# Causal linear attention with sums by ones, values by parts and unread products between stages

### What does this kernel compute?

```python
x = x + mla(ln(x)); x = x + ffn(ln(x)); x = x + delta(ln(x)); x = x + ffn(ln(x))
x = x + _L1_attn_a_ref(ln(x)); x = x + moe(ln(x)); x = x + soft(ln(x)); x = x + moe(ln(x))

def _fastmax_causal_p1(q, k, v):
    qn = max over tokens of |q|; kn = max over tokens of |k|      # one number per head
    q, k = q / qn, k / kn
    kv = cumsum(k[..., :, None] * v[..., None, :], axis=2)
    num = cumsum(v, axis=2) + einsum('bhnd,bhnde->bhne', q, kv)
    den = arange(1, n + 1) + einsum('bhnd,bhnd->bhn', q, cumsum(k, axis=2))
    return num / den[..., None]
```

### Which lines change?

The denominators are summed by products with 64 columns of ones, one for each head, so that they stand in banks 4 and 5 already repeated over the head's 64 rows. VectorE adds the count in two instructions and takes the reciprocal of 128x1024. The repeating products, ScalarE's copy of them and the unit and selecting matrices go. The values are computed by parts (three fp32r passes) from value weights split beforehand. In the preparation the norms of one side are taken for all tiles before those of the other, the running sum is taken in four parts, the fold's order is changed, and the third expert weight gets its own buffer and is split at the end of the loop. Unread products (`fill`: n float32 products of 512 columns into a bank that nothing reads) are put in five places; the old branch for k == 4 was never reached.

```diff
@@ ln_tensor
                 after_group(g)
-                if k == 4:
-                    fill(pe, 3 if g == G - 1 else 2, bank[4])
+                if k == 2 and g < G - 1:
+                    fill(pe, 2, bank[4])
+                if k == 6 and g == 2:
+                    fill(pe, 4, bank[4])
@@ mla_tensor
                 scores(n)
+                if n == 1:
+                    fill(pe, 2, bank[7])
@@ cla_gpsimd
+            pool.wait_ge(c_wvd, 1)
+            pool.tensor_tensor(c_wvr[:, 1], c_wvT.rearrange("p h d -> p (h d)"), c_wvr[:, 0].bitcast(F32), ALU.subtract
+                               ).then_inc(c_wvd, 1)
             pool.wait_ge(c_norm, 3)
             pool.tensor_tensor(c_r[0:2 * NH, 1:2], c_r[0:2 * NH, 0:1], mhalf[0:2 * NH, 0:1], ALU.pow).then_inc(c_norm, 1)
-            split_low(pool, 2)
-            pool.wait_ge(c_norm, 7)
             for t in range(T):
...
+            split_low(pool, 2)
@@ cla_scalar
-                if n in (12, 18, 31):
-                    split_high(act, (12, 18, 31).index(n))
+                if n == 22:
+                    act.wait_ge(later_load, LATER)
+                    act.activation(c_wvr[:, 0], c_wvT.rearrange("p h d -> p (h d)"), ACT.Copy).then_inc(c_wvd, 1)
+                if n in (12, 18):
+                    split_high(act, (12, 18).index(n))
...
-                if t:
-                    act.wait_ge(c_rpm, t)
-                    act.activation(c_rep.rearrange("p (a j) n -> p a (j n)", a=2), pair[2][:, :, :], ACT.Copy
-                                   ).then_inc(c_rpc, 1)
...
+                if t == T - 1:
+                    split_high(act, 2)
@@ cla_vector
-            dve.tensor_tensor_scan(c_cum, xnT[:, XO:XO + S], c_zero, 0.0, ALU.add, ALU.add).then_inc(c_norm, 1)
-            dve.wait_ge(g_split, 3)
-            dve.memset(c_kv, 0.0)
+            def running_sum(g):
+                if g:
+                    dve.wait_ge(c_cumd, g)
+                dve.tensor_tensor_scan(c_cum[:, NB * g:NB * (g + 1)], xnT[:, xcol(g)], c_zero[:, 0:NB],
+                                       c_cum[:, NB * g - 1:NB * g] if g else 0.0, ALU.add, ALU.add).then_inc(c_cumd, 1)
+            running_sum(0)
...
-                dve.wait_ge(c_dm, t + 1)
-                c(dve.scalar_tensor_tensor(c_den[:, 0], bank[4][:, 0:P], float(P * t), c_cnt, ALU.add, ALU.add))
-                dve.reciprocal(c_den[:, 1], c_den[:, 0]).then_inc(c_rdd, 1)
                 if t < T - 1:
                     for i in range(4):
...
+                            dve.tensor_tensor(c_kv[:, hs, :], own, c_kv[:, hs, :], ALU.add).then_inc(c_kvd, 1)
...
+                dve.wait_ge(c_dm, t + 1)
+                for a in range(2):
+                    dve.scalar_tensor_tensor(c_rep[:, a].rearrange("p (j n) -> p j n", j=4),
+                                             bank[4 + a].rearrange("p (j n) -> p j n", j=4), float(P * t),
+                                             c_cnt.unsqueeze(1).broadcast_to([P, 4, P]), ALU.add, ALU.add
+                                             ).then_inc(c_rdd, 1)
+                dve.wait_ge(c_rdd, 2 * t + 2)
+                dve.reciprocal(c_rep, c_rep).then_inc(c_rcd, 1)
@@ cla_tensor
             ln_group_tensor(pe, 4, 0)
+            fill(pe, 2, bank[4])
             ln_group_tensor(pe, 4, 1)
+            fill(pe, 2, bank[4])
             pe.wait_ge(c_wlo, 2)
             for n in range(2 * T):
-                t, side = divmod(n, 2)
+                side, t = divmod(n, T)
...
             pe.matmul(bank[4][:, 128:128 + 2 * NH], c_ones[0:2 * NH, :], c_diag[0:2 * NH, :]).then_inc(c_norm, 1)
+            fill(pe, 3, bank[7])
...
-            def repeat(t):
-                pe.wait_ge(c_rdd, t + 1)
...
-                for q in range(NH // 4):
-                    for a in range(2):
-                        rows, j = slice(CD * a, CD * (a + 1)), 4 * a + q
-                        ins = pe.matmul(bank[4 + a][:, P * q:P * (q + 1)], c_sel[rows, j], c_den[rows, 1],
-                                        tile_position=(CD * a, 0))
-                ins.then_inc(c_rpm, 1)
+            def sums(t):
...
+                for j in range(NH // 2):
+                    if j % 2 == 0:
+                        pe.wait_ge(c_zd, 4 * t + j // 2 + 1)
+                    for i in range(2):
+                        ins = pe.matmul(bank[4 + j // 4][CD * i:CD * (i + 1), P * (j % 4):P * (j % 4 + 1)],
+                                        c_ones[:, 0:CD], c_z[:, 2 * j + i, :], tile_position=(0, CD * i))
+                ins.then_inc(c_dm, 1)
...
                 for a in range(2):
-                    ins = pe.matmul(pair[2][:, a, :], xnT[:, xtile(t)], c_wvT[:, 8 * a:8 * (a + 1), :])
+                    if t:
+                        pe.wait_ge(c_rdd, 2 * (t - 1) + a + 1)
+                    for q, (v, w) in enumerate(PARTS):
+                        ins = pe.matmul(bank[4 + a], xr[:, v, P * t:P * (t + 1)], c_wvr[:, w, NB * a:NB * (a + 1)],
+                                        start=(q == 0), stop=(q == 2))
                 ins.then_inc(c_vm, 1)
...
-                pe.wait_ge(c_zd, 4 * t + 4)
-                for j in range(4):
-                    for i in range(4):
-                        ins = pe.matmul(bank[4][32 * i:32 * (i + 1), 0:P], c_unit[:, j, :], c_z[:, 4 * i + j, :],
-                                        start=(j == 0), stop=(j == 3), tile_position=(0, 32 * i))
-                ins.then_inc(c_dm, 1)
+                if t == 0:
+                    ends_of_chunks()
+                sums(t)
@@ moe_sync, first expert stage
                     sp.wait_ge(x_ready, 20)
+                    sp.wait_ge(g_split, 3)
@@ moe_tensor, first expert stage
                             pe.wait_ge(c_vhd, T)
+                            pe.wait_ge(g_split, 3)
```

More of the change, by code:

```diff
@@ L1430, in program @@
         qk_load = sem("qk_load")
-        g_stage = [sem(f"g_stage{i}") for i in range(2)]
+        g_stage = [sem(f"g_stage{i}") for i in range(3)]
         g_split = sem("g_split")
@@ L1446, in later_weights @@
             for j in range(3):
-                if j == 2:
-                    sp.wait_ge(g_split, 1)
                 source = I["G_w13"][:, j].rearrange("p e h -> p (e h)") if j < 2 else I["G_w2"].rearrange("p e a n -> p (e a n)")
-                sp.dma_start(g_raw[:, j % 2, :], source).then_inc(g_stage[j % 2], 16)
+                sp.dma_start(raw_of(j), source).then_inc(g_stage[j], 16)
         LATER = 128
@@ L1464, in program @@
         c_ch = arena.take(NH)
-        c_ones = arena.take(P)
         c_mask = arena.take(P)
-        c_cnt = arena.take(P)
+        arena.at += 2 * P
         c_cnti = arena.take(P, dtype=I32)
         c_cum = arena.take(S)
[L1470 to L1477, removed]
+        c_zero = arena.take(NB)
+        arena.at -= NB
+        c_rep = arena.take(2, NB)
+        g_raw2 = arena.take(NX * GI)
         raw_words = arena.at
@@ L1487, in program @@
         work_words = arena.at
+        arena.at = c_wnat_words + (13 * T + G) * NE + 8 * T + 4 * G * NE + G * P
+        c_vs = arena.take(NH // 2, T)
+        c_ones = arena.take(P)
+        c_cnt = arena.take(P)
         arena.at = raw_words
@@ L1494, in program @@
             c_wr.append(rounded.take(2, NH * CD))
+        rounded.at = 4 * S + 2 * NX * GI
+        c_wvr = rounded.take(2, NH * CD)
         rounded.at = XR_WORDS
@@ L1503, in program @@
         c_norm = sem("c_norm")
+        c_cumd = sem("c_cumd")
+        c_wvd = sem("c_wvd")
+        c_rcd = sem("c_rcd")
         c_am = sem("c_am")
@@ L1521, in program @@
         c_rdd = sem("c_rdd")
-        c_rpm = sem("c_rpm")
-        c_rpc = sem("c_rpc")
         c_out = sem("c_out")
@@ L1527, in program @@
         g_whi = sem("g_whi")
+        raw_of = lambda j: g_raw[:, j] if j < 2 else g_raw2
         def split_high(act, j):
-            act.wait_ge(g_stage[j % 2], 16 * (j // 2 + 1))
-            act.activation(g_w[j], g_raw[:, j % 2, :], ACT.Copy).then_inc(g_whi, 1)
+            act.wait_ge(g_stage[j], 16)
+            act.activation(g_w[j], raw_of(j), ACT.Copy).then_inc(g_whi, 1)
         def split_low(pool, j):
             pool.wait_ge(g_whi, j + 1)
-            pool.tensor_tensor(g_wlo[j], g_raw[:, j % 2, :], g_w[j].bitcast(F32), ALU.subtract).then_inc(g_split, 1)
+            pool.tensor_tensor(g_wlo[j], raw_of(j), g_w[j].bitcast(F32), ALU.subtract).then_inc(g_split, 1)
+        A_ORDER = (2, 3, 0, 1)
         def cla_gpsimd(pool):
@@ L1541, in cla_gpsimd @@
             pool.memset(c_mask, 1.0)
[L1542 to L1546, removed]
             pool.iota(c_cnti, [[1, P]], base=1, channel_multiplier=0).then_inc(c_consts, 1)
@@ L1550, in cla_gpsimd @@
             pool.affine_select(out=c_mask, in_=c_mask, compare_op=ALU.is_ge, fill=0.0, base=0,
-                               pattern=[[1, P]], channel_multiplier=-1)
-            for j in range(4):
-                ins = pool.memset(c_unit[:, j, j:j + 1], 1.0)
```

(92 more changed lines are left out.)

### What did one profiled run look like?

One profiled execution on the slowest core, in us unless ns is written; L12 is line 12 of the kernel. 1 busy time (PEld: TensorE's weight loads), 2 busy tenths in 40 slices (PEclk: granted clock), 3 DMA queues, 4 the chain that ended last, 5 costly groups with the idle time before them and its releaser, 6 DMA issues.

```text
span 1319.8 us, 22554 instructions
## 1 busy us (share of the span) xinstructions
PE 1229.4 (93%) x8536; PEld 871.9 (66%) x8538; DVE 908.6 (69%) x2134; ACT 717.8 (54%) x1091; POOL 522.8 (40%) x538
## 2 busy tenths in 40 slices
PE   7999998999897979799999999899997999999998
PEld 4222222233477678688888888778775899987886
DVE  6788788778657768765657576576664566676665
ACT  4888998988532238333332333455554444465554
POOL 5122156557644236333322333355653000055554
PEclk9899999899998989799999999999998999999999
DMA  3043734000100022000000000131000000112200
GB/s 77 25 75 66 122 69 62 1 2 0 42 1 1 1 90 85 1 1 2 1 2 1 2 2 2 65 129 51 14 1 0 1 1 1 65 46 84 79 2 17
DMA packets 18734, 42.56 MB, mean 32 GB/s; under 512 B 4353, under 2 KB 9697, under 8 KB 17121
## 3 DMA queue, kind: packets, MB, share of 16 engines
q1 hardware_dynamic: 17776, 40.90, 12.2%
q10 hardware_dynamic: 848, 0.21, 0.1%
HBM read 35.20 MB, written 5.90 MB: 31 GB/s over the span
## 4 chain that ended last, share of the span: by engine, by line
PE 72%; DVE 14%; ACT 7%; issue 4%; POOL 3%; POOLq 0%; ACTq 0%; DVEq 0%
PE pair L1993 12%; PE pair L2154 6%; PE pair L711 5%; PE pair L1791 5%; ACT arena L471 4%; PE pair L2360 4%; PE pair L696 4%; PE pair L1825 4%; PE pair L2333 3%; PE pair L1759 3%; PE pair L1867 2%; PE pair L1813 2%; PE pair L1850 2%; PE pair L1855 2%; PE pair L1831 2%
## 5 line engine op out<-in xcount | busy, mean ns | idle before, releaser
L471 ACT ACTIVATE arena<-pair 128x1024 f32<-128x1024 f32 (+3 forms) x320 | 260.8, 928 | 36.7 <-PE pair L696 36.2
L576 DVE TENSOR_SCALAR arena<-arena 128x1024 f32<-128x1024 f32 (+3 forms) x320 | 209.1, 681 | 50.3 <-ACT arena L471 46.7
L1993 PE MATMUL pair<-rounded 128*128 128x512 f32 x864 | 222.1, 393 | 0.0
L2064 POOL TENSOR_TENSOR arena<-arena 128x512 f32<-128x512 f32 x128 | 165.5, 1294 | 129.0 <-ACT arena L2003 128.9
L1993 PEld LDWEIGHTS pair<-rounded 128*128 128x128 f32 x864 | 161.3, 189 | 34.1 <-ACT arena L2003 0.4
L2020 DVE TENSOR_TENSOR pair<-pair,arena 128x512 f32<-128x512 f32 x144 | 100.4, 698 | 93.7 <-POOL arena L2064 89.5
L711 PE MATMUL pair<-arena 128*9 128x512 f32 (+3 forms) x1280 | 152.6, 550 | 10.4 <-DVE arena L576 5.0
L696 PEld LDWEIGHTS pair<-rounded 36*128 36x128 f32 x640 | 53.8, 192 | 137.8 <-ACT arena L471 96.2
L1573 POOL TENSOR_TENSOR arena<-arena 128x512 f32<-128x512 f32 x64 | 80.2, 1288 | 157.8 <-ACT rounded L1609 149.8
L696 PE MATMUL pair<-rounded 36*128 36x512 f32 (+1 forms) x640 | 126.5, 459 | 13.4 <-DVE rounded L565 4.6
L2003 ACT ACTIVATE arena<-pair 128x512 f32<-128x512 f32 x144 | 86.0, 597 | 95.4 <-PE pair L1993 94.7
(11 more groups left out here) (366 smaller groups left out, 2213.1 us busy)
## 6 DMA issues: line engine op xcount, KB each, us to landing
arena<-combine SPq DMA_DIRECT2D x32, 512.0 KB, 5.5
rounded<-split_parts SPq DMA_DIRECT2D x36, 192.0 KB
arena<-in_G_w SPq DMA_DIRECT2D x3, 1152.0 KB, 11.8
split_parts<-rounded SPq DMA_DIRECT2D x8, 384.0 KB, 3.6
split_parts<-rounded SPq DMA_DIRECT2D x8, 192.0 KB, 2.2
x<-in_x SPq DMA_DIRECT2D x4, 256.0 KB, 3.7
arena<-in_C_wqkT SPq DMA_DIRECT2D x1, 1024.0 KB, 4.7
arena<-in_C_wnat SPq DMA_DIRECT2D x1, 1024.0 KB, 4.8
```

Source lines behind the costliest of these rows:

```text
L471: act.activation(pring[:, r % 6, :, c:NB], home[m][:, :, c:NB], ACT.Exp, scale=float(1.0 / np.sqrt(np.float32(DQK)))).then_inc(a_exp, 1)
L576: dve.tensor_scalar(pring[:, r, :, c:NB], pring[:, r, :, c:NB], 1.0 / top, top, ALU.max, ALU.min).then_inc(a_clip, 1)
L1993: ins = pe.matmul(bank[mm % 2] if a == 0 else bank[2 + mm % 4], source[:, GI * e + P * i:GI * e + P * (i + 1)], xr[:, v, NB * b:NB * (b + ...
L2064: pool.tensor_tensor(g_s[:, mm % 3, :], g_s[:, mm % 3, :], weights_of(rep, b)[:, e - 1, :], ALU.mult).then_inc(g_sw, 1)
```

### What were the times without the change?

| what | value |
|---|---|
| median of 3 runs | 1320.66 us (1319.58 to 1326.6) |
| profiled execution, its time / span | 1321.54 us / 1319.8 us |
| TensorE busy | 1229.4 us, 93% of the span |
| VectorE / ScalarE / GpSimd busy | 908.6 / 717.8 / 522.8 us |
| mean granted TensorE clock | 0.973 |
| from 570 to 600 us: PE, DVE busy; granted clock | 30.00, 17.04 us; 1.00 |
| from 540 to 570 us: PE, DVE busy; granted clock | 24.04, 20.92 us; 0.84 |
| VectorE's remainders (L1689), masked scores (L1701) | 691, 682 ns each, four of each a step |
| VectorE's state update (L1727) | 400 ns each, four a step |
| the scan (L1662), 128x2048 | 4.41 us |

### Faster or slower?

Slower: a run takes 7.3% more time than it did.

The changed kernel takes 1419.38 us (median of 4 runs, 1413.87 to 1424.5) where the kernel before takes 1320.58 us (1319.58 to 1326.6) in the same comparison: the ratio is 1.0734, with a 95% interval of 1.0705 to 1.0763. It is slower by 99 us. The profiled execution has a span of 1418.5 us against 1319.8 us, 98.7 us more, and a mean granted clock of 0.955 against 0.973. One execution further down, of the kernel with the pause filled, was slow (2518.55 us) and is left out of its comparison.

A forecast was written before the change was run, and what follows sets the result against it. The prediction took TensorE to bound the loop before the change and VectorE's round, with the large reciprocal, after it. 1320.7 + 73 + 5 - 10 = 1389 us, and 1400 us with part of the clock's loss; range 1370 to 1440.

The forecast's parts named there:

- TensorE's own work falls by 0.5 us a step: Causal linear attention's loop: repeats and grouped sums go, values get cheaper, sixteen sums add 1.82 us; TensorE's step about 17.2 us.
- The reciprocal costs 6.55 us: VectorE in the loop: 1,024 instead of 128 elements a partition, at 6.25 ns for each one more, take 6.55 us.
- VectorE's round becomes the bound, 22.6 us a step: Loop: remainder, TensorE's products, additions and reciprocal in turn take 22.6 us a step, of which TensorE waits over 5.
- TensorE falls to the lower clock after each pause: Loop: pauses may lower TensorE's clock, adding 2 to 3 us a step, up to 40 us; half a chance on some.
- Pauses of 4.9 us in each of 15 steps, 73 us at full clock: Loop: each of 15 steps takes 4.9 us more because of VectorE's round, 73 us together.
- The running sum in four parts: The 4.4 us scan is cut in four, counted within the savings of together about 10 us.
- Some 5 us at the end: End of the loop: the output waits for the last reciprocal, some 5 us more.
- About 10 us less elsewhere: Diagonal no longer beside GpSimd's 5 us subtraction, scan cut in four, unread products perhaps keeping the clock up: about 10 us less.

### Why was the prediction right in its direction and cause, and 19 us short in size?

The main cause of the 99 us is one instruction. The change has VectorE take the reciprocal of 128x1024 instead of 128x128 in every tile of causal linear attention; it takes 6.55 us instead of 0.95 us, and stands in program order ahead of the remainders on which the scores wait. With only 128 of the 1,024 elements inverted, and everything else of the change in place, the kernel took 1301.81 us instead of 1419.38 us; with a copy of the same 1,024 elements in its place 1300.60 us. The kernel before took 1321.95 us beside these two, so the rest of the change is a gain of about 20 us, which the one instruction turns into a loss.

**TensorE's own work falls by 0.5 us a step: right.** Without the large reciprocal a step took 17.18 us against 17.73 us, 0.55 us less. The sums by ones took 1.75 us (1.82 forecast) and the values by parts 1.38 us (1.48 forecast).

**The reciprocal costs 6.55 us: right to the hundredth.** It was read from two small ones, 178 ns for 4 elements and 953 ns for 128. A copy of as many elements took 0.69 us, so the price is the division's. The Trainium skill, VectorE: DVE Perf Modes, section "First, the fixed hardware budget", says that the reciprocal is an iterative divide on the first two slices of the pipe, with a repeat count of eight. By that rule it should cost several times a simple operation on each element; the trace agrees, with 6.25 ns an element against 0.69 us / 1,024 = 0.67 ns for the copy.

**VectorE's round becomes the bound, 22.6 us a step: right.** The round is the circle of waits from one tile's remainders over TensorE's products and the reciprocal to the next tile's remainders. With the clock's part taken out, by five unread products in each pause, one step took 22.32 us and the mean of 13 steps was 22.6 us. That VectorE had 5.73 us of idle time in the same step did not help, since the reciprocal can't start before the sums are in and nothing behind it starts before it ends. Its place in the chain is not all: over the 14 steps from the second tile's scores to the last tile's VectorE was busy 245.0 us, 17.5 us a step, where it was busy 11.1 us a step before, and TensorE's own step is 17.2 us. So even a better place for the reciprocal, which no run here tried, would leave VectorE about as loaded as TensorE.

**TensorE falls to the lower clock after each pause: right in kind, too small in the sum. This term is nearly all of the 19 us.** The forecast allowed 2 to 3 us a step, "up to 40 us", at half a chance, and put 11 us into its number. The scores ran at a granted clock of 0.63 and took 4.6 us instead of 2.95 us, after 5.27 us of idle time. With the pause filled they ran at 1.00 and took 3.02 us. The Trainium skill, TensorE: Matmul & The Clock Gate, section "HAM oscillation — how this bites in real kernels", describes a kernel whose wait before each tile throttles the array again every time; this trace shows the same pattern, with 0.63 in the scores behind a pause. The clock cost 1.9 us a step on average, 26 us over 14 steps (one of them took 25.0 us, with scores of 5.49 us), and the last tile's scores lost 1.6 us more (4.55 us against 2.95 us before).

Another 3.0 us of clock were lost in the first step, ahead of the first large reciprocal, so they do not hang on it. After idle stretches of 1.11 and 0.80 us the granted clock fell there to 0.50 (554.5 to 558.5 us). In the kernel with the small reciprocal, whose code is the same up to there, it stayed at 1.00 after the same stretches. The chains of waits, first with the 128x1024 reciprocal, then with the small one (L1669 are parts of the running sum, L1805 the products of their last columns, L1833 the sums by ones):

```profile
548.17 1.20 DVE arena L1669
549.40 1.29 DVE arena L1669
550.72 1.29 DVE arena L1669
552.05 2.40 PE pair L1805 x16
554.82 3.68 PE pair L1833 x32
```

```profile
557.98 1.97 PE pair L1805 x16
560.31 1.97 PE pair L1833 x32
```

Together the clock cost about 31 us, 20 us more than the 11 us of the forecast.

**Pauses of 4.9 us in each of 15 steps, 73 us at full clock: 3 us too much.** At full clock 14 steps cost 4.6 us more each, 64.6 us. In the first step the pause added 5.5 us (from the second tile's projection to its scores 9.0 us, against 3.5 us with the small reciprocal). That is 70 us.

**The running sum in four parts, counted as a gain only: this step failed, by 3 us.** It moved three parts, 1.2 to 1.3 us each, and the products of the last columns from ahead of the first scores into the first step, where the sums wait for them. From the first scores to the second tile's scores it took 15.4 us before and 18.2 us with the small reciprocal, at full clock in both, so 2.8 us are lost to work of the first step that the reciprocal does not touch. That it is this work is read from the chain above; no run took it out alone. That the 3 us missed here and the 3 us too much in the pauses cancel is luck.

**Some 5 us at the end: right.** It cost 6.2 us, of which 1.6 us are the clock counted above.

**About 10 us less elsewhere: right, with part of it in doubt.** The first scores come 9.4 us earlier, 7.5 us of that between the last product of the norms and the first scores (21.1 us before, 13.6 us after). The factors' diagonal, 5.00 us before beside GpSimd's subtraction, took 0.24 us. The other 1.9 us lie ahead of that, where four traces of the same code start the products of the norms anywhere from 480.3 to 491.8 us, so they show nothing. The unread products are worth 5.5 us by the medians (1424.87 us without them, with overlapping intervals), of which 3.3 us lie ahead of the softmax attention's first scores.

The sum by stages is 1319.8 - 9.4 + 11.3 + 90.5 + 6.2 + 0.1 = 1418.5 us, the span of the profile. By causes it is 70 us of pauses, 31 us of clock, 3 us of work moved into the first step and 4.6 us at the end, less 9.4 us: about 99 us.

### What carries over to other kernels?

Before a small operation is widened to spare a repeat or a copy, price it per element from two of its sizes in the trace: repeating the finished reciprocal cost 1.09 us on a full TensorE, inverting the repeated sums cost 5.6 us more on VectorE. Ask next what stands behind the instruction in program order, because idle time ahead of it doesn't pay for its length; and add it to the engine's load, which here rose from 11.1 to 17.5 us a step beside TensorE's 17.2 us. A pause of TensorE of this length cost more than itself here, since the work behind it ran at the lower clock: 4.6 us a step for the pause and 1.9 us for the clock.

### What did the runs show of the hardware?

A copy of 128x1024 float32 from SBUF to SBUF took 0.69 us on VectorE, where additions of 128x512 from PSUM took 0.68 us each; I had expected 1 to 1.4 us. The reciprocal showed no gain from its greater width: 953 ns for 128 elements and 6,553 ns for 1,024 are 6.25 ns for each one more, the same as from 4 to 128. The granted clock stood at 1.00 throughout the 5.2 us pause in the window of the profile and at 0.63 in the 4.6 us of work behind it, so the drop shows beside the work and not beside the pause that precedes it. The clock can also differ between executions in the same code: in the first tile's step, behind the same short idle stretches, the sums by ones took 3.68 us at 0.50 in the changed kernel's trace and 1.97 us at 1.00 in the trace with the small reciprocal.
